# Attention scores from joined high and low halves in two products, and scatters that wait for TensorE's step

## The diff under test

Queries and keys of a head are laid out anew for pairs 1 to 15. `q_both` holds, for one head, the high half of the queries in its own 64 rows and the low half in the other 64; `k_twice` holds the high half of the keys in both. One product over 128 rows then gives high x high plus low x high, and a second over 64 rows gives high x low. `move_q` makes four tiles' worth of moves per group, where it made two, and waits for the high halves of the keys as well. The two memsets of `q_pad` go. The scatters of the last three pairs' rows to `places` are spread by a table, one or two to a step, and each waits for TensorE's transposes or gate-and-up products of a step; the scatters to `results` wait for the same kind of mark.

```diff
--- before.py
+++ after.py
@@ -137,7 +137,8 @@
         zeros = sb("zeros", [P, 512])
         qkf = sb("qkf", [P, 2, 512])
         q_nat = sb("q_nat", [P, 2, 4, 2, 2, 256], F16)
-        q_pad = sb("q_pad", [P, 2, 2, 8, 256], F16)
+        q_both = sb("q_both", [P, 2, 8, 256], F16)
+        k_twice = sb("k_twice", [P, 2, 8, 256], F16)
         keys = sb("keys", [P, 2, 2, 8, 256], F16)
         v = sb("v", [P, 2, 2, 2, NH, VW], F16)
         qmax = sb("qmax", [P, 2, 4])
@@ -190,7 +191,7 @@
 
 
         names = """in_small in_wo in_wd in_wgu
-        zeroed consts pad_zero ones_v blank_ok blank_in part_max absmax largest_mm row_max_ok spread_mm scales scales2
+        zeroed consts  ones_v blank_ok blank_in part_max absmax largest_mm row_max_ok spread_mm scales scales2
         w_hi w_scaled v_scaled w_lo wo_hi wo_scaled wo_lo fac_out d_hi d_lo gu_hi gu_lo gu_pool pool_part magnitudes_out magnitudes_in bias_half bias_zero bias_out bias_in wgT_mm wgT_ok setup
         factors stat stat_agg pool_add rstd_ok xhat_ok ctx_ok x_bias prep_mm prep_hi
         qk_mm qk_copied first_high first_split qk_high act_high act_split qk_split v_mm v_hi misc_free
@@ -416,20 +417,28 @@
             def move_q(q, g):
 
                 sp.wait_ge(s["score_mm"], q * 8 - 2 + 2 * g)
-                for t in (4 * g, 4 * g + 1):
+                for t in range(4 * g, 4 * g + 4):
+                    high_only = t % 4 >= 2
                     if t in DIRECT:
-                        sp.wait_ge(s["act_split"], direct_before(q, t) + 1)
+                        sp.wait_ge(s["act_high" if high_only else "act_split"], direct_before(q, t) + 1)
                     else:
-                        sp.wait_ge(s["qk_split"], copied_before(q, t) + 1)
-                    blk = 4 * g + 2 * (t % 2)
+                        sp.wait_ge(s["qk_high" if high_only else "qk_split"], copied_before(q, t) + 1)
+                    if t % 2 == 0:
+                        continue
                     for odd in range(2):
-                        rows = slice(64 * odd, 64 * odd + 64)
-                        sp.dma_start(q_pad[rows, :, odd, blk:blk + 2, :],
-                                     q_nat[rows, q % 2, blk // 2, :, :, :]).then_inc(q_moved[g], 16)
+                        own, other = (slice(64 * k, 64 * k + 64) for k in (odd, 1 - odd))
+                        if high_only:
+                            to = k_twice[:, odd, 4 * g:4 * g + 4, :]
+                            high = keys[own, q % 2, HI, 4 * g:4 * g + 4, :]
+                            moves = ((own, high), (other, high))
+                        else:
+                            to = q_both[:, odd, 4 * g:4 * g + 4, :].rearrange("p (b i) n -> p b i n", b=2)
+                            moves = ((rows, q_nat[own, q % 2, 2 * g:2 * g + 2, half, :, :]) for rows, half in ((own, HI), (other, LO)))
+                        for rows, part in moves:
+                            sp.dma_start(to[rows], part).then_inc(q_moved[g], 16)
 
             sp.wait_ge(s["blank_ok"], 2)
             clear(0)
-            sp.wait_ge(s["pad_zero"], 2)
             for q in range(1, PAIRS):
                 for g in range(2):
                     move_q(q, g)
@@ -548,7 +557,7 @@
                 if t in DIRECT:
                     wait(act, "score_mm", q * 8 - 8)
                     if t in (1, 4) and q > 2:
-                        act.wait_ge(q_moved[t // 4], 64 * (q - 2))
+                        act.wait_ge(q_moved[t // 4], 128 * (q - 2))
                     nc.scalar.activation(qk_item(par, t, HI).rearrange("p i n -> p (i n)"), qk_bank[:, :],
                                          ACT.Copy).then_inc(s["act_high"], 1)
                 else:
@@ -745,11 +754,6 @@
             nc.gpsimd.memset(blank[:, :, 0:P + 1], 0.0).then_inc(s["blank_ok"], 1)
             nc.gpsimd.memset(blank[:, :, P + 1:ROW].bitcast(I32), NOWHERE).then_inc(s["blank_ok"], 1)
             pool.wait_ge(s["blank_ok"], 2)
-            nc.gpsimd.memset(q_pad[64:128, :, 0], 0.0).then_inc(s["pad_zero"], 1)
-            pool.wait_ge(s["pad_zero"], 1)
-            nc.gpsimd.memset(q_pad[0:64, :, 1], 0.0).then_inc(s["pad_zero"], 1)
-            pool.wait_ge(s["pad_zero"], 2)
-
             inverse_root("stat_agg", 2, mv, var_eps, rstd, "rstd_ok", 1)
             normal_rows(0)
             pool.wait_ge(s["scales"], 1)
@@ -769,7 +773,7 @@
                 if t == 0:
                     wait(pool, "score_mm", q * 8 - 8)
                 if t in (0, 5) and q > 2:
-                    pool.wait_ge(q_moved[t // 4], 64 * (q - 2))
+                    pool.wait_ge(q_moved[t // 4], 128 * (q - 2))
                 nc.gpsimd.tensor_tensor(qk_item(par, t, HI), each, zeros[:, :].rearrange("p (i n) -> p i n", i=2),
                                         ALU.add).then_inc(s["qk_high"], 1)
                 wait(pool, "qk_high", k + 1)
@@ -849,6 +853,20 @@
                 pool.wait_ge(s["pool_part"], pool_parts[0])
                 nc.gpsimd.tensor_tensor(bd_half[:, LO, :], bd_sb[:, :], bd_half[:, HI, :], ALU.subtract).then_inc(s["bias_half"], 1)
                 nc.gpsimd.tensor_tensor(bgu_half[:, LO], by_part, bgu_half[:, HI], ALU.subtract).then_inc(s["bias_half"], 1)
+
+            LAST_ROWS = {(16, 1): ((13, 0, 0),), (16, 2): ((13, 0, 1),), (16, 3): ((13, 1, 0),), (16, 4): ((13, 1, 1),),
+                         (16, 5): ((14, 0, 0),), (16, 6): ((14, 0, 1),), (16, 7): ((14, 1, 0),), (17, 0): ((14, 1, 1),),
+                         (17, 5): ((15, 0, 0), (15, 0, 1)), (17, 6): ((15, 1, 0), (15, 1, 1))}
+
+            def last_rows(p, r):
+
+                unit = (p - PAIRS) * STEPS + r - 1
+                for k, (q, row, c) in enumerate(LAST_ROWS.get((p, r), ())):
+                    if k == 0:
+                        wait(pool, "t_mm", unit + 1)
+                    else:
+                        wait(pool, "gu_mm", unit)
+                    scatter(q, (row,), (c,))
 
             def adds_before(p):
 
@@ -876,8 +894,8 @@
                     gate_up(GU_POOL[p, r])
                 if (p, r) == (PAIRS - 2, 4):
                     split_biases()
-                if (p, r) == (PAIRS, 5):
-                    scatter(p - 2, (0,), (0,))
+                if p == PAIRS and r < 6:
+                    last_rows(p, r)
                 if r == 6 and pair_live(p - 1):
                     adds = adds + 1
                     inverse_root("stat2_agg", p * 2, mv2, var_eps2, rstd2, "rstd2_ok", adds)
@@ -892,17 +910,12 @@
                     denominators(p - 2)
                 if r == 4 and p >= PAIRS:
                     finish_rows(p - 2)
-                if (p, r) == (PAIRS + 1, 5):
-                    scatter(p - 2, (0, 1))
-                if (p, r) == (PAIRS, 6):
-                    scatter(p - 2, (0,), (1,))
-                    scatter(p - 2, (1,))
+                if p > PAIRS or p == PAIRS and r >= 6:
+                    last_rows(p, r)
                 if p <= PAIRS and pair_live(p - 3):
                     if r == 0:
                         finish_rows(p - 3)
-                    if p == PAIRS and r == 1:
-                        scatter(p - 3, (0, 1))
-                    elif p < PAIRS and r in (1, 2, 4, 5):
+                    if p < PAIRS and r in (1, 2, 4, 5):
                         scatter(p - 3, (r // 4,), ((r + 2) % 3,))
 
             over_pairs(pool, step)
@@ -911,6 +924,10 @@
                 if block_live(q, 5):
                     for t in range(tiles(q - 5)):
                         wait(pool, "z_ok", q * 2 - 9 + t if tiles(q - 5) == 2 else q * 2 - 8)
+                        if t == 0:
+                            wait(pool, "t_mm", min(q + 1, BPAIRS))
+                        else:
+                            wait(pool, "gu_mm", min(q, BPAIRS))
                         to = rows_in[:, (q - 5) % NBUF, t, P + 1:ROW].bitcast(U32)
                         nc.gpsimd.indirect_dma_start(
                             out=results, out_offset=bass.IndirectOffsetOnAxis(ap=to, axis=0),
@@ -1452,14 +1469,14 @@
                 wait(pe, "exp_ok", n - 1)
                 for k in range(4):
                     blk = 4 * half + k
+                    to = score_bank[r % 2][:, k * P:(k + 1) * P]
                     if p == 0:
-
                         a = [q_nat[rows, par, blk // 2, h, k % 2, tok] for h in range(2)]
                         b = [keys[rows, par, h, blk, tok] for h in range(2)]
+                        last = three(to, a[HI], a[LO], b[HI], b[LO])
                     else:
-                        a = [q_pad[:, h, odd, blk, tok] for h in range(2)]
-                        b = [keys[:, par, h, blk, tok] for h in range(2)]
-                    last = three(score_bank[r % 2][:, k * P:(k + 1) * P], a[HI], a[LO], b[HI], b[LO])
+                        nc.tensor.matmul(to, q_both[:, odd, blk, tok], k_twice[:, odd, blk, tok], start=True, stop=False)
```

(3 more changed lines are left out.)

## The program it belongs to

```python
def reference(x, ctx_1024, L0_xattn_W_qkv, L0_xattn_W_out, L0_xattn_b_out, L0_ffn_Wg, L0_ffn_bg, ...):
    def _L0_xattn_ref(x_q, x_kv, W_qkv, W_out, b_out):
        ...
        dots = jnp.einsum('bhqd,bhkd->bhqk', q, k) * scale      # head size 64
        attn = jax.nn.softmax(dots, axis=-1)
        out = jnp.einsum('bhqk,bhkd->bhqd', attn, v)
        return out.transpose(0, 2, 1, 3).reshape(b, sq, inner) @ W_out + b_out
    def _L0_ffn_ref(...):
        ...
        top_vals, top_idx = jax.lax.top_k(xt @ Wg.T + bg, 2)    # two of 16 experts
        cw = jnp.einsum('tk,tke->te', softmax(top_vals), onehot)
        gu = jnp.einsum('th,ehf->tef', xt, Wgu) + bgu[None]
        gate, up = jnp.minimum(gu[..., ::2], 7), jnp.clip(gu[..., 1::2], -7, 7)
        gated = (up + 1.0) * gate * jax.nn.sigmoid(gate * 1.702)
        out = jnp.einsum('teh,te->th', jnp.einsum('tef,efh->teh', gated, Wd) + bd[None], cw)
    x = x + _L0_xattn_ref(_layernorm(x, axis=-1), ctx_1024, ...)
    x = x + _L0_ffn_ref(_layernorm(x, axis=-1), ...)
    return x
```

## Baseline

| what | value |
|---|---|
| time, median of 3 | 595.8 us |
| the profiled execution's own time | 595.37 us |
| its span | 593.4 us |
| TensorE matmuls busy | 519.8 us (88%) |
| VectorE busy | 521.1 us (88%) |
| ScalarE busy | 482.2 us (81%) |
| GpSimd busy | 465.3 us (78%) |
| score products from `q_pad`, 3 lines x 480 | 87.1 us busy each line, overlapping |
| scatters to `results`, 72 | 72.0 us busy, 1000 ns each; idle before them 21.8 us |
| scatters to `places`, 64 | 66.1 us busy, 1032 ns each |
| moves to `q_pad`, 120 | 128 KB each, 2.4 us to landing |
| mean granted TensorE clock | 0.973 of full |

### One profiled run, no edit

How to read it: one execution, slowest core, us unless ns; L and a number is a source line. 1 busy time by engine, 2 the same in 40 slices (tenths; PEclk the granted TensorE clock), 3 DMA queues, 4 the chain that set the end, 5 groups by cost and what they waited for, 6 DMA issues and landing times.

```text
span 593.4 us, 19978 instructions
## 1 busy us (share of the span) xinstructions
PE 519.8 (88%) x6712; PEld 443.9 (75%) x6712; DVE 521.1 (88%) x1496; ACT 482.2 (81%) x1364; POOL 465.3 (78%) x567
## 2 busy tenths in 40 slices
PE   1898999999999999999999999999867777999800
PEld 0567899899999998989888899998756555666500
DVE  4879999999999999999999999999997879877616
ACT  0898999999999999999999999999966565766500
POOL 8995766789898988989898898988884577777730
PEclk9999999999999999999999999999989999999955
DMA  9793175129307384930762293075603232333139
GB/s 267 198 328 72 11 211 186 39 55 328 89 11 196 79 273 126 316 87 12 229 190 50 71 317 87 25 239 168 125 16 93 60 96 78 99 91 96 48 128 314
DMA packets 69702, 81.63 MB, mean 138 GB/s; under 512 B 8116, under 2 KB 47564, under 8 KB 69604
## 3 DMA queue, kind: packets, MB, share of 16 engines
q1 hardware_dynamic: 56244, 67.60, 39.5%
q0 software_dynamic: 4352, 8.47, 4.3%
q10 hardware_dynamic: 9008, 4.30, 2.7%
HBM read 18.82 MB, written 46.31 MB: 110 GB/s over the span
## 4 chain that ended last, share of the span: by engine, by line
PE 63%; DVE 16%; issue 7%; ACT 7%; ACTq 2%; DMA 2%; POOL 1%; SPq 0%; POOLq 0%; DVEq 0%
PE bank L1372 15%; PE bank L1371 15%; PE bank L1373 14%; PE bank L1489 8%; PE bank L1537 4%; PE bank L1578 2%; ACT probs L612 2%; DMA ctx_sb<-results 2%; DVE pT L1238 2%; DVE qmax L1217 2%; ACTq L511 1%; POOL results L915 1%; DVE o_nat L1273 1%; PE bank L1627 1%; PE bank L1611 1%
## 5 line engine op out<-in xcount | busy, mean ns | idle before, releaser
L612 ACT ACTIVATE probs<-bank,nbias 128x128 f32<-128x128 f32 x512 | 146.4, 369 | 4.2
L1238 DVE TENSOR_TENSOR pT<-bank,pT 128x512 f16<-128x512 f32 x128 | 87.2, 681 | 9.3 <-ACT pT L631 6.9
L915 POOL DMA_INDIRECT results<-z,stage x72 | 72.0, 1000 | 21.8 <-issue 17.8
L1217 DVE TENSOR_REDUCE qmax<-bank 128x4 f32<-128x512 f32 x128 | 86.8, 678 | 0.6 <-PE bank L1373 0.6
L1373 PE MATMUL bank<-keys,q_pad 128*128 128x128 f16 x480 | 87.1, 220 | 0.0
L1372 PE MATMUL bank<-keys,q_pad 128*128 128x128 f16 x480 | 87.1, 220 | 0.0
L1371 PE MATMUL bank<-keys,q_pad 128*128 128x128 f16 x480 | 87.1, 220 | 0.0
L814 POOL DMA_INDIRECT places<-payload,slots x64 | 66.1, 1032 | 21.9 <-issue 12.1
L1489 PE MATMUL bank<-ident,probs 128*128 128x128 f32 x512 | 78.7, 277 | 3.7 <-DVE pT L1238 3.1
L631 ACT ACTIVATE pT<-bank 128x512 f16<-128x512 f32 x128 | 78.2, 611 | 4.3 <-PE bank L1489 3.9
L1371 PE MATMUL bank<-xT,w_qkv 128*128 128x256 f16 x256 | 69.9, 273 | 1.1 <-DVE xT L961 0.8
(11 more groups left out here) (266 smaller groups left out, 1949.6 us busy)
## 6 DMA issues: line engine op xcount, KB each, us to landing
places<-z SPq DMA_DIRECT2D x8, 4160.0 KB, 14.7
q_pad<-q_nat SPq DMA_DIRECT2D x120, 128.0 KB, 2.4
stage<-places SPq DMA_DIRECT2D x64, 65.0 KB
ctx_sb<-results SPq DMA_DIRECT2D x14, 256.0 KB, 4.7
ctx_sb<-in_ctx_dram ACTq DMA_DIRECT2D x4, 512.0 KB, 10.7
stage<-in_L_ffn_Wgu_dram SPq DMA_DIRECT2D x1, 2048.0 KB, 9.4
out_dram<-x_sb ACTq DMA_DIRECT2D x7, 256.0 KB, 5.8
stage<-in_L_xattn_W_qkv_dram SPq DMA_DIRECT2D x3, 512.0 KB, 6.8
```

Source lines behind the costliest of these rows:

```text
L612: last = nc.scalar.activation(probs[:, b, k, :], score_bank[b][:, k * P:(k + 1) * P], ACT.Exp, bias=nbias[:, b, k:k + 1], scale=exp_scale)
L915: nc.gpsimd.indirect_dma_start(out=results, out_offset=bass.IndirectOffsetOnAxis(ap=to, axis=0), in_=z[:, (q - 5) % NZ, t, :], in_offset=None,
L1217: nc.vector.tensor_reduce(qmax[:, r % 2, :], score_bank[r % 2][:, :].rearrange("p (h k) -> p h k", h=4), AX.X, ALU.max).then_inc(s["qmax_o ...
L1238: nc.vector.tensor_tensor(pT[:, r % 2, LO, :], pt_bank[:, :], pT[:, r % 2, HI, :], ALU.subtract).then_inc(s["pt_lo"], 1)
```

## On the chip

New time over old: 1.117, so slower.

The kernel after takes 665.3 us (median of 8 runs, 664.5 to 667.2), the kernel before 595.8 us beside it: a ratio of 1.117 (95% interval 1.1155 to 1.1187), so 70 us slower. I had forecast 590.0.

The account below looks back on a forecast made before the run. It took VectorE as the score stage's limit once TensorE was relieved, and GpSimd's scatters as setting the end. 595.8 - 6.5 (VectorE idle time) + 0.7 (moves) = 590.0 us, range 584.5 to 597.0.

Parts of the forecast that it names:

- eight products at the pace of twelve: TensorE's scores, pairs 1 to 15: at 0.056 us each, eight products instead of twelve free 0.22 us a step, 27 us over 120 steps.
- the strongest one: Rival: second group's moves land some 0.6 us late for 15 pairs, gated scatters slip, VectorE gives nothing: 599 us; slower 0.17.
- The saving: Score stage: VectorE becomes the limit with 13.5 us of idle time, of which half goes, 6.5 us.
- The moves: Score stage: sixteen moves a pair instead of eight; the last land about 269.8, scores at 270.42, margin shrinking; costs about 0.7 us.
- The scatters: Behind the attention: GpSimd's scatters set the end and keep their number; new waits mostly met already, changing nothing.

## Looking back

### Why the prediction was wrong

**The main cause.** The change made the two products of a head differ in row count, 128 and then 64. Each change of row count between neighbouring products costs TensorE about 0.10 us, in both directions: products start 0.16 us apart across a change and 0.056 us without one. With eight changes a step, eight products took 1.27 us where twelve had taken 0.67, and 0.60 us x 120 steps is 72 us, against 69.5 us measured. (The transposes behind the scores took 0.05 us a step more as well, and TensorE stood idle for 4 us less.) The runs show the cause from both sides. With both products over 128 rows and all else kept (the second then adds a product of low halves that belongs to no head), the kernel took 595.6 us instead of 665.3; with four changes a step 617.75, with two 602.8. And the kernel before, with only one of its three products cut from 128 rows to 64, went from 596.4 to 692.2 us.

**The step that failed: eight products at the pace of twelve.** The prediction took 0.056 us for each product, read from a stretch in which all have 128 rows, and turned four products fewer into 0.22 us saved a step. The product count was right, the price of the new kind of neighbour was missing, and no rival in the prediction had it: the strongest one ended at 599 us. The diff shows the cue, `q_both[:, ...]` followed by `q_both[rows, ...]`. The trace of the kernel before had the price too. Pair 0 there uses 64-row products between 128-row work:

```profile
41.91 0.19 PE L1373 MATMUL bank<-v,pT 128*128 128x65 f16 x1
42.04 0.23 PE L1371 MATMUL bank<-keys,q_nat 64*128 64x128 f16 x1
42.11 0.22 PE L1372 MATMUL bank<-keys,q_nat 64*128 64x128 f16 x1
...
42.66 0.22 PE L1373 MATMUL bank<-keys,q_nat 64*128 64x128 f16 x1
42.81 0.65 PE L1489 MATMUL bank<-ident,probs 128*128 128x128 f32 x4
```

The products on v start about 0.03 us apart, but 0.13 us lie before the first 64-row product; inside the group it is 0.06, and 0.15 us lie behind the last. Pair 0 has two such gaps in each of its eight steps; the kernel after has eight in each of 120 steps. The prediction did not use these lines. The Trainium skill, "TensorEngine Tiling (Array Packing)", section Key Properties, says that changing the tiling mode drains TensorE. If row count sets that mode, the gaps here agree with it in both directions; the page's statement would then explain the mechanism, while the runs show only the gaps.

**The saving, had the changes of row count not cost anything: mis-sized too.** The prediction expected half of VectorE's 13.5 us of idle time back, 6.5 us, less 0.7 for the moves. With the third product left out of the kernel before and nothing else changed, the gain was 3.8 us (592.6 against 596.4), and VectorE's idle time in the score stage fell from 13.5 to 10.2 us, a quarter and not a half. TensorE, idle for 7.9 us in the stage before, then stood idle for 19.7 us, so 27 us of its time were worth about 4. That VectorE and ScalarE leave little to win was right in kind; a half was too much.

**The moves: the mechanism was right, the price too small.** The prediction had the four `k_twice` moves landing 0.6 us ahead of the scores that need them, with that margin shrinking as TensorE got faster. In the run with eight 128-row products the last of them was issued when the prediction had it, but took 3.70 us to land and not 2.4: it landed at 271.19 us instead of 269.8, and TensorE waited 0.90 us for it. With these moves the gain was nil (595.6 us, 0.9996 of the kernel before), without them there was one (592.6 us, 0.9947), so they cost up to about 2.9 us where the prediction had 0.7. (The first of the two kernels also has the scatter part, which alone changed nothing.) About 1.2 us of the difference between the two profiled executions is more busy time of TensorE at a slightly lower granted clock, and that need not be due to the moves. In the kernel after TensorE never waited for them, since it was late itself.

**The scatters: the time was right, the reason only in part.** The prediction said that the scatters' new waits would mostly be met already and change nothing. Alone on the kernel before, the scatter part took 595.98 us, a ratio of 0.9998 (0.9989 to 1.0008), so it changed nothing. But four scatters to `places` did wait for TensorE, 6.1 us in all. GpSimd's idle time for the tile `slots` just behind them fell from 7.7 to 3.8 us, which makes up for much of it; that this is why nothing came of the waits is a reading that no run isolates. From the last score product to the last scatter the kernel took 127.9 us before and 127.5 after.

**Not settled.** With two changes a step TensorE's scores took 0.64 us a step, less than the 0.67 before, and the kernel was still 7 us slower than before. In the profile of the score stage that is 2.3 us more busy time of TensorE, whose transposes behind a 64-row product took 0.50 us instead of 0.44, and 4.0 us more idle time. At most 2.5 us per 300 us of that idle time lies where the new moves are awaited, and no run took the moves away there. Nor did any run put a product on the lower 64 rows beside one on the upper 64, so what such a change costs is not shown.

### What to carry to other kernels

Before costing a product that covers fewer rows, look at the row count of its neighbours and count the changes per step, not the products: here one change cost 0.10 us, nearly as much as two products of 128 columns at 0.056 us each. Keep one row count by padding with zeros (as the kernel before did), or group products of like row count (with two changes a step this kernel still took 602.8 us), and read the price from start-to-start times, as busy time and single durations hide it. And when three engines are each above 95% busy, relief for one of them is worth little: take away its work alone before building the layout that would allow it.
